# Spreading VectorE's side work, packing the remainder pairs, and six one-hot tables in place of ten

**Trace summary.** How to read it: one execution, slowest core, us unless ns; L and a number is a source line. 1 busy time by engine, 2 the same in 40 slices (tenths; PEclk the granted TensorE clock), 3 DMA queues, 4 the chain that set the end, 5 groups by cost and what they waited for, 6 DMA issues and landing times.

```text
span 1017.9 us, 15504 instructions
## 1 busy us (share of the span) xinstructions
PE 852.9 (84%) x5966; PEld 683.7 (67%) x5966; DVE 622.0 (61%) x884; ACT 550.4 (54%) x1056; POOL 550.5 (54%) x468
## 2 busy tenths in 40 slices
PE   1183889797979899797979797979899797988897
PEld 1142668686858677686868685858677686867575
DVE  3574866667685766766666667585767666653211
ACT  3252655555565746565555555565746555555543
POOL 6787877777757576675747574747576000000000
PEclk9576979898999989898989898998989898999999
DMA  8211011111101010110101010101010000010000
GB/s 256 67 17 25 16 19 46 19 45 20 46 17 45 18 44 11 24 34 19 44 16 46 17 45 17 45 17 46 17 44 10 20 4 15 14 42 13 22 1 0
DMA packets 32502, 32.72 MB, mean 32 GB/s; under 512 B 12742, under 2 KB 29126, under 8 KB 32300
## 3 DMA queue, kind: packets, MB, share of 16 engines
q1 hardware_dynamic: 17580, 27.90, 9.6%
q0 software_dynamic: 14848, 3.83, 3.6%
HBM read 21.19 MB, written 0.01 MB: 21 GB/s over the span
## 4 chain that ended last, share of the span: by engine, by line
PE 67%; DVE 12%; ACT 7%; POOL 6%; issue 6%; DMA 1%; SPq 0%; ACTq 0%; DVEq 0%
PE side_b L690 14%; PE ring L627 7%; PE acc L646 6%; POOL X L300 6%; PE acc L647 6%; PE acc L648 6%; PE side_c L662 4%; DVE OH L508 4%; DVE ZH L478 3%; PE side_a L684 3%; ACT Z L313 2%; PE side_b L684 2%; PE side_a L685 2%; PE side_b L686 2%; PE side_a L686 2%
## 5 line engine op out<-in xcount | busy, mean ns | idle before, releaser
L300 POOL DMA_INDIRECT X<-tbl,idx x464 | 550.3, 1186 | 233.8 <-issue 138.4
L313 ACT ACTIVATE Z<-ring 128x512 f32<-128x512 f32 x448 | 263.6, 598 | 88.9 <-PE ring L627 88.7
L478 DVE CAST ZH<-Z 128x1024 fp32r<-128x1024 f32 x192 | 136.1, 709 | 251.6 <-ACT Z L313 249.4
L646 PE MATMUL acc<-ZH,W0H 128*128 128x512 f32 x384 | 229.8, 598 | 55.5 <-DVE ZL L486 55.5
L486 DVE TENSOR_TENSOR ZL<-Z,ZH 128x1024 fp32r<-128x1024 f32 x192 | 234.8, 1223 | 2.0
L627 PE MATMUL ring<-XT,SEL 117*128 117x512 bf16 x448 | 184.1, 419 | 11.9 <-ACT Z L313 10.5
L690 PEld LDWEIGHTS side_b<-G,W 128*128 128x128 f32 x1248 | 153.0, 192 | 8.1 <-ACT G L359 1.1
L647 PE MATMUL acc<-ZL,W0H 128*128 128x512 f32 x384 | 155.9, 406 | 0.0
L648 PE MATMUL acc<-ZH,W0L 128*128 128x512 f32 x384 | 155.6, 405 | 0.0
L690 PE MATMUL side_b<-G,W 128*128 128x128 f32 x1248 | 153.8, 275 | 0.5 <-ACT G L359 0.5
L646 PEld LDWEIGHTS acc<-ZH,W0H 128*128 128x128 f32 x384 | 80.1, 209 | 68.4 <-DVE ZL L486 65.8
(11 more groups left out here) (113 smaller groups left out, 1062.6 us busy)
## 6 DMA issues: line engine op xcount, KB each, us to landing
idxb<-sids SPq DMA_DIRECT2D x16, 640.0 KB
XB<-X SPq DMA_DIRECT2D x256, 40.0 KB
X<-tbl,idx POOLq DMA_INDIRECT x464
W<-w1t SPq DMA_DIRECT2D x1, 2496.0 KB, 13.6
G<-tsm SPq DMA_DIRECT2D x1, 625.0 KB
Z<-wt SPq DMA_DIRECT2D x1, 512.0 KB, 11.4
idxb<-wt SPq DMA_DIRECT2D x1, 512.0 KB, 3.5
G<-sel SPq DMA_DIRECT2D x1, 468.0 KB
```

The costliest lines, as they stand in the source:

```text
L300: nc.gpsimd.indirect_dma_start(out=X[:, t % 2, f * D:(f + 1) * D], out_offset=None, in_=tables[f], in_offset=bass.IndirectOffsetOnAxis(ap= ...
L313: A(Z[:, zslots(g).start + k, :], ring[(2 * g + k) % RING][:, :], ACT.Square).then_inc(z_done, 1)
L478: nc.vector.tensor_copy(ZH[:, slots(g), :], Z[:, zslots(g), :]).then_inc(zh_done, 1)
L646: MM(out, W0H[:, j, :], ZH[:, z, :], start=False, stop=False)
```

**Timings so far.**

| | before |
|---|---|
| time, median of 3 runs | 1018.59 us (1017.88 to 1021.25) |
| time of the profiled execution | 1019.69 us |
| its span | 1017.9 us |
| TensorE matmuls busy | 852.9 us (84%) |
| VectorE busy | 622.0 us (61%) |
| ScalarE busy | 550.4 us (54%) |
| GpSimd busy, 464 gathers | 550.5 us (54%) |
| mean granted TensorE clock | 0.921 |

**Reference program.**

```python
e = jnp.stack([tbl_0[ids[:, 0]], ..., tbl_38[ids[:, 38]]], axis=1)     # (2048, 39, 16)
x0 = h = e
outs = []
for W in (W0, W1):                                  # W0 (128, 39*39, 1), W1 (128, 39*128, 1)
    Wr = W[:, :, 0].reshape(128, 39, h.shape[1])
    h = jnp.einsum('bfd,bqd,hfq->bhd', x0, h, Wr)   # (2048, 128, 16)
    outs.append(h)
z = jnp.sum(jnp.concatenate(outs, axis=1), axis=2)  # (2048, 256)
h = jnp.maximum(jnp.concatenate([z, dense_ctx], axis=1) @ W_top1 + b_top1, 0.0)
h = jnp.maximum(h @ W_top2 + b_top2, 0.0)
y = h @ W_top3
```

**Modification.**

- Four tables of 1000 rows move from the one-hot matmuls to the gathers: 33 gathers and 6 one-hot tables to a tile, in two halves of three.
- The two groups of 12 left-over pairs (two chunks of the columns) are summed into one bank by two matmuls, in different rows, and squared, cast and subtracted once.
- The one-hot tables are built one at each half step, not in clusters; the split of the gathered rows stays at half steps 18 and 20, except for the first loop turn, where it moves to 22 and 23.
- The ring of sums has four banks in place of three. The third side bank goes: the turned H and the outer products use one bank in turn, and one-hots and the second layer share the other.
- The first tile's gather is split in 26 and 7 tables, the MLP's weights are prepared inside the first tile, and the last unit of an MLP chunk is placed behind the first of the next.

```diff
-PT = FULL + 1
+PT = FULL + 2
-RROWS = HL + REST
+RROWS = HL + 2 * REST
-SMALL = (4, 9, 13, 14, 15, 16, 18, 20, 23, 24)
+SMALL = (4, 9, 13, 14, 15, 16)
+FIRST_PARTS = ((0, 26), (26, NBIG))
 RING = 3
+BANKS = 4
-OH_AT = (18, 22)
+OH_AT = (8, 17)
 XT_AT = (24, 26)
-HT_AT = (6, 7, 8, 9)
-G_AT = (10, 11, 12, 13, 14, 15, 16, 17, 22, 23, 24, 25, 25, 26, 27, 27)
-L2_AT = (6, 6, 6, 6, 7, 8)
-SPLIT_AT = 9
-BUILD_B = {9: 4, 10: 4}
-CONVERT_AT = 11
-BUILD_A = {11: 2, 12: 2, 13: 2}
-BUILD_A_LATE = (0, 1)
+SPLIT_AT = (18, 20)
+FIRST_SPLIT_AT = (22, 23)
+HT_AT = (4, 5, 6, 7)
+G_AT = (8, 9, 10, 11, 12, 13, 14, 15, 20, 21, 22, 23, 24, 25, 26, 27)
+L2_AT = {0: 5, 1: 5, 2: 4, 3: 5, 4: 5, 5: 5, 6: 5, 7: 5}
+BUILD_AT = ((0, 1, 2, 3, 4, 5, 6, 7), (9, 10, 11, 12, 13, 14, 15, 16))
+CONVERT_AT = 18
...
             def square(g, k):
-                act.wait_ge(sums_filled, 2 * g + k + 1)
+                u = uses(g) + k
+                act.wait_ge(sums_filled, u + 1)
...
-                if n < NT:
+                if n < NT and h % 14 != 1:
                     square(STEPS * n + h // 2, h % 2)
...
-                    nc.vector.tensor_copy(ZF[0:RROWS, :, :], Z[0:RROWS, zslots(g), :]).then_inc(zh_done, 1)
+                    nc.vector.tensor_copy(ZF[0:RROWS, :], Z[0:RROWS, zslots(g).start, :]).then_inc(zh_done, 1)
...
+                    for half in range(2):
+                        if n + 1 < NT and h in BUILD_AT[half]:
+                            build(n + 1, half, BUILD_AT[half].index(h))
...
-                at_least(pe, z_done, 2 * g + k + 1 - RING)
+                if r == 0:
+                    u = uses(g)
+                    at_least(pe, z_done, u + 1 - BANKS)
+                    last = MM(ring[u % BANKS][:, :], SEL[:, FULL + k, :],
+                              XT[:, n % 2, :, DG * (2 * m + k):DG * (2 * m + k) + DG], start=(k == 0), stop=(k == 1))
+                    if k == 1:
+                        last.then_inc(sums_filled, 1)
+                    return
+                u = uses(g) + k
+                at_least(pe, z_done, u + 1 - BANKS)
...
             def outer(t, g):
-                out = g_bank(g)[:, 0:FX * NB]
+                out = gbank
...
                     q = HT_AT.index(h)
                     if q == 0:
                         pe.wait_ge(h_drained, CH * n)
-                        at_least(pe, g_drained, NG * t - 1)
-                    elif q == 1:
-                        at_least(pe, l2_drained, t)
+                        pe.wait_ge(x1_low, 2 * n)
                     else:
-                        pe.wait_ge(ht_low, 4 * t + q - 1)
+                        pe.wait_ge(ht_low, 4 * t + q)
                     turn_h(t, q)
...
-                        if g < 2:
-                            pe.wait_ge(ht_low, 4 * t + 3 + g)
-                        else:
-                            pe.wait_ge(g_drained, NG * t + g - 1)
-                        outer(t, g)
+                    if g == 0:
+                        pe.wait_ge(ht_low, 4 * t + 4)
+                    else:
+                        pe.wait_ge(g_drained, NG * t + g)
+                    outer(t, g)
...
             for t in range(NT):
-                at_least(pool, part_l, t - 1)
+                at_least(pool, part_l, t if t >= 2 else 0)
```

More of the change, by code:

```diff
@@ L78, in pairs @@
         place[i, j] = tile, row
-        for r in (row,) if tile < FULL else (HH + row, LH + row, HL + row):
-            left[tile, r], right[tile, r] = i, j
+        if tile < FULL:
+            left[tile, row], right[tile, row] = i, j
+        else:
+            for r in (HH + row, LH + row, HL + row):
+                left[FULL, r], right[FULL, r] = i, j
+                left[FULL + 1, REST + r], right[FULL + 1, REST + r] = i, j
     return every, left, right, place
@@ L137, in dlrm @@
         combat = w0at + 2 * PT * HID
[L138 to L142, removed]
+        COMB = gflat[:, combat:combat + (FULL + 1) * P].rearrange("p (t m) -> p t m", m=P)
+        hflat = H[:, :, :].rearrange("p b d -> p (b d)")
+        TS = hflat[0:VR, 0:KT * NS * D].rearrange("p (j s d) -> p j s d", j=KT, s=NS)
+        ztflat = ZT[:, :, :].rearrange("p o b -> p (o b)")
+        W0P = ztflat[:, 0:PT * HID].rearrange("p (t h) -> p t h", h=HID)
+        wt2at = PT * HID
+        WT2S = ztflat[:, wt2at:wt2at + TOP1 // P * TOP2].rearrange("p (t m) -> p t m", m=TOP2)
+        wtdat = wt2at + TOP1 // P * TOP2
+        WTDS = ztflat[0:DROWS, wtdat:wtdat + TOP1]
         ZTH, ZTL = ZH[:, 4:6, :], ZL[:, 4:6, :]
@@ L154, in dlrm @@
         WT1L = W0L[:, :, :].rearrange("p (q a) h -> p q (a h)", q=2)
-        ring = [ctx.enter_context(nc.psum_tensor(f"ring{n}", [P, NCOL], F32)) for n in range(RING)]
+        ring = [ctx.enter_context(nc.psum_tensor(f"ring{n}", [P, NCOL], F32)) for n in range(BANKS)]
         acc = [ctx.enter_context(nc.psum_tensor(f"acc{n}", [P, NCOL], F32)) for n in range(2)]
@@ L159, in dlrm, with x1bank @@
         B_BANK = ctx.enter_context(nc.psum_tensor("side_b", [P, NCOL], F32))
-        C_BANK = ctx.enter_context(nc.psum_tensor("side_c", [P, NCOL], F32))
-        turnb = C_BANK[:, :].bitcast(BF16)
-        def unit_bank(u):
[L164 to L170, removed]
+        turnb = B_BANK[:, :].bitcast(BF16)
+        turna = A_BANK[:, :].bitcast(BF16)
+        ohbank = B_BANK[:, SIDE:SIDE + OH_HALF * 3 * D]
+        gbank = A_BANK[:, 0:FX * NB]
+        def x1bank(part):
+            return A_BANK[:, 0:HG * FX] if part else B_BANK[:, SIDE:SIDE + HG * FX]
+        def unit_bank(u):
+            return ring[u % BANKS][:, :]
         s_in = sem("constants_loaded")
@@ L223, in zslots, with uses, gathered_by, split_at @@
             return slice(k, k + 2)
-        mlp_at = {h: h - MLP_FROM for h in range(MLP_FROM, MLP_FROM + 3 * UNITS)}
+        def uses(g):
+            return 2 * step_pair(g) + (g + 6) // 7
+        def gathered_by(t):
+            own = (t // 2 + 1) * 16 * NBIG
+            return own - 16 * FIRST_PARTS[0][1] if t % 2 == 0 else own
+        def split_at(n):
+            return FIRST_SPLIT_AT if n == 0 else SPLIT_AT
+        def l2_at(n):
+            return L2_LAST_AT if n == NT else L2_AT
+        def place(c, m):
+            if m == UNITS - 1:
+                return UNITS * c + (UNITS if c < 2 else UNITS - 1)
+            return UNITS * c + m - (1 if m == 0 and 0 < c < 3 else 0)
+        unit_at = {place(c, m): (c, m) for c in range(NC) for m in range(UNITS)}
+        def mlp_at(h):
+            u = h - MLP_FROM
+            return unit_at[u] if 0 <= u < 3 * UNITS else None
         block = ctx.enter_context(nc.Block())
@@ L302, in _ @@
                         in_offset=bass.IndirectOffsetOnAxis(ap=idx[:, t, f:f + 1], axis=0),
-                    ).then_inc(gathered[t % 2], 16)
+                    ).then_inc(gathered_first if t == 0 and f < FIRST_PARTS[0][1] else gathered[t % 2], 16)
         @block.scalar
@@ L320, in drain_h, with first_part, second_part @@
                   ACT.Copy).then_inc(h_drained, 1)
-            def first_part(t):
-                act.wait_ge(gathered[t % 2], (t // 2 + 1) * (16 * NBIG))
-                at_least(act, xt_filled, 2 * t)
[L325 to L329, removed]
+            def first_part(t, f0=0, f1=NBIG):
+                if f1 < NBIG:
+                    act.wait_ge(gathered_first, 16 * f1)
+                else:
+                    act.wait_ge(gathered[t % 2], gathered_by(t))
+                at_least(act, xt_filled, 2 * t)
+                A(X3[:, :, 0, f0:f1], X[:, t % 2, f0 * D:f1 * D].rearrange("p (f d) -> p d f", d=D),
+                  ACT.Copy).then_inc(part_h, 1)
+            def second_part(t, f0=0, f1=NBIG):
+                act.wait_ge(part_r, t + (1 if f1 < NBIG else 2))
+                A(X3[:, :, 1, f0:f1], X[:, t % 2, f0 * D:f1 * D].rearrange("p (f d) -> p d f", d=D),
+                  ACT.Copy).then_inc(part_m, 1)
             def copy_small(t, half):
@@ L417, in _ @@
             copy_small(0, 1)
[L418 to L422, removed]
+            for f0, f1 in FIRST_PARTS:
+                first_part(0, f0, f1)
+                second_part(0, f0, f1)
             drain_xt(0, 0)
-            drain_xt(0, 1)
             act.wait_ge(w0_ready, 2)
-            act.wait_ge(s_topl, 2)
             for n in range(NT + 2):
@@ L437, in _ @@
                         copy_small(n + 1, OH_AT.index(h))
-                    if n + 1 < NT and h == 2 * SPLIT_AT:
+                    if n + 1 < NT and h == split_at(n)[0]:
                         first_part(n + 1)
-                    if n + 1 < NT and h == 2 * SPLIT_AT + 2:
+                    if n + 1 < NT and h == split_at(n)[1]:
                         second_part(n + 1)
+                    if n == 0 and h == PREPARE_AT:
+                        prepare_mlp()
                     for c in range(CH):
@@ L448, in _ @@
                         out1(t - 1)
-                    if 2 <= n and h == len(L2_AT) - 1:
+                    if 2 <= n and h == max(l2_at(n)):
```

(163 more changed lines are left out.)

119 lines of the change are left out of this document (63 added, 56 removed).

**After the run.** Run time went up by 0.55%.

The changed kernel took 1024.24 us, the median of nine runs (1021.37 to 1027.89), against 1018.59 us for the kernel before in the same runs: a ratio of 1.0055, 95% interval 1.0041 to 1.0068. It is slower by half a per cent. The profiled execution took 1021.66 us, with a span of 1019.9 us.

The account below looks back on a forecast made before the run. TensorE, held up by VectorE, set the pace; after the change GpSimd's gathers would, at about 50 us a tile. 1018.6 - 64 (14 tiles) + 5 (head) - 4 (MLP) gave about 955 us; predicted 953 us, range 925 to 988 us.

Parts of the forecast that it names:

- 5.6 us of waits a turn behind VectorE's cluster: In each repeated tile, TensorE loses about 5.6 us to low parts and one-hots behind VectorE's splitting and table building.
- TensorE alone would come to 48 us: In each repeated tile, TensorE's time without GpSimd's limit: 54.6 - 5.6 - 2 - 1.9 + 3 = 48 us.
- 2 us of lower clock: In each repeated tile, the slow stretch after a TensorE stall costs an estimated 2 us, to be regained.
- 1.9 us of one-hot matmuls: In each repeated tile, one-hot matmuls fall from 160 to 96; at 1.18 us for 40, 1.9 us less.
- The 3 us for the single bank: In each repeated tile, turns of H in one bank wait for ScalarE's copy and VectorE's subtraction; 3 us allowed.
- GpSimd as the limit: In the repeated tiles, 33 gathers at 1.52 us make GpSimd the limit, with a tile of about 50 us.
- the 50.2 us forecast as the floor: In each repeated tile, GpSimd's 33 gathers at 1.52 us each take 50.2 us.
- 10 us in the head, half hidden: In the head, eight more gathers ahead of the second tile cost about 10 us; the later split hides half.
- 4 us were forecast: In the tail, the regrouped MLP may return 4 us.
- The way to the other side: Each of four turns of H stalls TensorE about 3 us, clock falling: tile 57 us, kernel about 1050; slower, chance 0.07.

**Why the prediction was wrong.**

The prediction was 953 us, 925 to 988 us, from a sum in which TensorE alone would need 48 us a turn and GpSimd, with 33 gathers of 1.52 us, would set a turn of 50 us in place of 54.6 us. Measured were 1024.24 us and a turn of 54.4 us.

**The main cause.** The change took the waits behind VectorE's cluster out of each turn and put in as much waiting elsewhere: over thirteen turns of the trace TensorE waited 75.5 us before and 85.4 us after, and its busy time fell only from 634.6 to 621.9 us. The larger part of the new waiting comes from having the turned H and the outer products share one side bank, the rest from the order of the work in VectorE's and ScalarE's queues. With a second side bank put back, and the fourth bank of the ring given up for it, the kernel took 977.1 us, 47 us less. With the single bank kept, but the one-hot tables built earlier and the gathered rows split two half steps earlier, it took 994.0 us, 30 us less. With both it took 947.8 us, 76 us less, on the same 33 gathers and six tables. So without the shared bank the change gives 3.3 us a turn (54.6 to 51.3 us), and the bank takes 3.1 us of it back.

**What the change removes, right in kind.** The prediction gave 5.6 us of waits a turn behind VectorE's cluster. Over the thirteen turns TensorE's wait for the low parts went from 44.8 us to nothing. But the 5.6 us held the wait for the one-hots too, and that did not fall at all (23.0 us before, 23.8 us after). The tables were spread so late that the last one of each half was still being built when its matmuls were due: with the tables built earlier and nothing else moved, the wait vanished and the kernel took 1000.0 us.

**The failed step: "TensorE alone would come to 48 us".** The prediction took the 5.6 us of waits off as a whole, put 3 us back for the single bank, and took off 3.9 us of TensorE's own time (2 us of lower clock and 1.9 us of one-hot matmuls). Measured, the waits grew from 5.8 to 6.6 us a turn and the busy time fell by 1.0 us, so TensorE came to 54.4 us. Of the 6.3 us between 48.1 and 54.4 us, the wait for the one-hots that was counted as gone is 1.8 us. The wait for the copies that spread `X1`, which had no term, is 1.5 us: the gap between the two groups of outer products, in which those copies run, shrank from 11.6 to 6.7 us. Nearly all the rest, 2.9 us, is TensorE's own time. On the waits, the prediction looked at where each one was, and not at what stands ahead of its releaser in the releaser's own queue: the subtraction behind a cast, the drain behind a split.

**TensorE's own time, mis-sized.** The one-hot matmuls were counted as 160 to 96 a turn and 1.9 us less. The trace has 1280 for 16 tiles, so it is 80 to 48, and at the 1.18 us for 40 that the prediction used, 0.9 us. TensorE's time on them fell by 1.4 us a turn (2.9 to 1.5 us), more than all its work together (1.0 us). So of the 2 us that the lower clock was to give back nothing is seen beyond these matmuls, though the granted clock in the turns rose from 0.94 to 0.98: the largest group of the others took 598 ns each before and 592 ns after. No run isolates the clock's share.

**The 3 us for the single bank, near in size and partly by luck.** They were meant for the turned H, and its waits are 21.0 us in thirteen turns, 1.6 us a turn. ScalarE's drain of the same bank after the outer products, which the prediction did not name, is another 21.4 us. Together they are 3.3 us a turn, and putting the second bank back shortened the turn by 3.1 us.

**GpSimd as the limit, right but not reached.** With ten tables and 29 gathers again, all else as changed, the turn stayed at 54.7 us: gathers did not set the pace of the measured kernel. Once the second bank was back they did: GpSimd then stood for 66% of the chain of work that ended last, and 33 gathers of 1.56 us made a turn of 51.3 us. They held it by little, for with 29 gathers beside two banks the turn was 50.9 us. The price of a gather was not fixed, either: with the tables and the split moved as well it was 1.43 us, and the turn 49.0 us, below the 50.2 us forecast as the floor.

**Head, sixteenth turn and tail.** Eight more gathers were priced at 10 us in the head, half hidden. The third turn started 9.5 us later, and with ten tables again 12.2 us earlier than that, so the gathers cost the head about 12 us and the rest of the change gave some 3 us back. The tail gave 9.2 us where 4 us were forecast. The sixteenth turn, in which TensorE had waited only 3.4 us, lost 4.5 us: 1.9 us in waits and the rest in TensorE's busy time. The prediction had no term for it, and no run isolates its cause.

**The way to the other side** was named as the one bank stalling each of the four turns of H by 3 us, for 1050 us. The bank was the right culprit. But it stalls two of the four turns of H, by 1.2 and 0.5 us, and as much again goes to the drain of the outer products; the kernel came out slower by half a per cent because the other gains were small, not because the bank cost 12 us a turn.

**What to carry to other kernels.**

Before side work is moved to other places in a hand-written order, write down for each new wait who releases it and what stands ahead of that release in the releaser's own queue; the waiting of an engine can move to other places without getting less, as here from 75.5 to 85.4 us over thirteen turns. A PSUM bank that is written by one engine and read by two others in turn costs a round trip for each use: with one bank the four turns of H followed each other by 3.1, 2.5 and 3.1 us, with two by 1.8, 2.5 and 2.5 us. The second bank was worth 47 us; the fourth bank of the ring, given up for it, had saved no wait in the repeated turns and one of 6.5 us in the head. Where the loads of the busiest engines fall and the time stays, waits are the first thing to look at, and moving instructions without changing the work (24 us here for the list that says when the one-hot tables are built) is a cheap test of that.

On the bank, the Trainium skill, "PSUM — Partial Sum Buffer", section "PSUM bank collisions raise a hardware error", says that two engines must not touch one bank in the same 32 partitions at once and that it is to be guarded by bank. The trace agrees in so far as the users of the shared bank follow each other: from 442.81 us on TensorE's turn of H ends at 443.41, ScalarE's copy runs from 443.45 to 444.05, VectorE's subtraction from 445.17 to 445.85, and TensorE writes again at 445.91 us. What happens without the guard no run here shows.

**What had not been expected of the hardware.**

A gather's length on GpSimd, the same instruction on the same tables, went with what VectorE did beside it: its mean from 400 to 800 us was 1.211 us in the changed kernel, 1.256 us with two banks, and 1.123 us with the tables and the split moved as well. In the changed kernel's timeline, 300 to 700 us, the 134 gathers that ran beside a subtraction for the low parts took 1.35 us in the mean, and the 128 others 1.07 us; in the kernel with two banks and the tables and the split moved 1.13 and 1.12 us. A longer gather also meets a subtraction more easily, so this is a correlation, and no run isolates it. The Trainium skill, "SBUF — State Buffer", section "SBUF: two separate sides", names a pair of ports that VectorE and GpSimd can hold only one at a time, for an operation of VectorE with two SBUF inputs only against a GpSimd operation that reads SBUF; that would fit the changed kernel's gathers, but it says that the later one waits until the other is done, and a mean difference of 0.28 us beside subtractions of 1.22 us doesn't show as much.
